# Head 0's output products moved into the second pair's last level, with a root of their own

## The diff under test

TensorE: head 0's first two output products are issued in the second pair's last level (step 8, where one keep-warm product was), the other two behind the solves of heads 2 and 3, in banks 4 and 5 instead of 0 to 3. The solves use banks 0 and 1 instead of 4 and 5. One keep-warm product behind the solves is gone. VectorE: head 0's mean square is taken in the level loop, its root and its four additions right behind the loop; head 1's mean square and the two low halves come after them. GpSimd: head 0's power is placed between head 3's sums, and heads 0 and 1 have a power each.

```diff
 # GpSimd
             for h in range(H):
                 pool.wait_ge(S["weighted"], 4 * h + 2)
                 after(pool, pool.tensor_tensor(branch[0][:, h], branch[0][:, h], branch[1][:, h], ALU.add), pool_step)
+                if h == 3:
+                    power_heads(2 * NT + 2, 0, 1)
                 pool.wait_ge(S["weighted"], 4 * h + 4)
...
-            power_heads(2 * NT + 2, 0, 2)
-            power_heads(2 * NT + 3, 2, 3)
-            power_heads(2 * NT + 4, 3, 4)
+            power_heads(2 * NT + 3, 1, 2)
+            power_heads(2 * NT + 4, 2, 3)
+            power_heads(2 * NT + 5, 3, 4)
 # TensorE
+            def out_projection(h, lo, hi):
+                pe.wait_ge(S["o_ready"], h + 1)
+                for t in range(lo, hi):
+                    n = h * NT + t
+                    b = n % 4 if h else 4 + t % 2
+                    if n >= 2 * NT:
+                        pe.wait_ge(S["x2_done"], n - 3)
+                    elif h == 0 and t >= 2:
+                        pe.wait_ge(S["x2_done"], t - 1)
+                    pe.matmul(bank[b][:, :], branch[0][:, h, t * P:(t + 1) * P], wod[:, h, :],
+                              start=True, stop=True).then_inc(S["m_done"], 1)
...
                 if step < 8:
                     weights_spread(step)
-                else:
+                if step == 8:
+                    pe.wait_ge(S["weighted"], 4 * H)
+                    pe.wait_ge(S["wod_scaled"], H)
+                    out_projection(0, 0, 2)
+                if step == 9:
                     pe.wait_ge(S["o_ready"], 2)
                     keep_warm(bank[7][:, :], 1)
             levels(0, between_first)
             levels(1, between_second)
-            pe.wait_ge(S["weighted"], 4 * H)
-            solved(2, 4)
-            solved(3, 5)
-            keep_warm(bank[7][:, :], 1)
+            solved(2, 0)
+            solved(3, 1)
+            out_projection(0, 2, NT)
             pe.wait_ge(S["o_ready"], 2)
             attended(2, 7)
-            pe.wait_ge(S["pow_wanted"], 2 * NT + 2)
+            pe.wait_ge(S["pow_wanted"], 2 * NT + 3)
             attended(3, 6)
-            pe.wait_ge(S["wod_scaled"], H)
...
-            out_projection(0, 0, NT)
+            pe.wait_ge(S["x2_done"], NT)
             square_sums(2, 4)
             out_projection(1, 0, 2)
             square_sums(3, 5)
 # ScalarE
-            keep_solved(2, 4)
-            keep_solved(3, 5)
+            keep_solved(2, 0)
+            keep_solved(3, 1)
 # VectorE
             for n in range(2 * NLV):
                 update(1, n // 2, n % 2)
                 if n in (3, 5):
                     add_attended(n // 2 - 1, 7)
                 if n < 2 * H:
                     weigh(n)
-            mean_square(0, 2, 6)
+                if n == 6:
+                    mean_square(0, 1, 6)
+            head_rsqrt(0, 1)
+            for t in range(NT):
+                add_projected(0, t)
+            mean_square(1, 2, 6)
 
             low(0, 0, 0)
             low(1, 0, 0)
             add_attended(2, 7)
-            head_rsqrt(0, 2)
+            head_rsqrt(1, 2)
             add_attended(3, 6)
-            for t in range(NT):
-                add_projected(0, t)
             mean_square(2, 3, 4)
```

More of the change, by code:

```diff
@@ L425, in _ @@
                                            ALU.mult).then_inc(S["lt_ready"], 1)
[L426 to L431, removed]
             def power_heads(n, lo, hi):
@@ L437, in power_heads @@
                                    ALU.pow).then_inc(S["pow_done"], 1)
-            power_heads(2 * NT + 2, 0, 2)
-            power_heads(2 * NT + 3, 2, 3)
-            power_heads(2 * NT + 4, 3, 4)
+            for h in range(H):
+                pool.wait_ge(S["weighted"], 4 * h + 2)
+                after(pool, pool.tensor_tensor(branch[0][:, h], branch[0][:, h], branch[1][:, h], ALU.add), pool_step)
+                if h == 3:
+                    power_heads(2 * NT + 2, 0, 1)
+                pool.wait_ge(S["weighted"], 4 * h + 4)
+                after(pool, pool.tensor_tensor(branch[2][:, h], branch[2][:, h], vP[:, h], ALU.add), pool_step)
+                pool.tensor_tensor(branch[0][:, h], branch[0][:, h], branch[2][:, h], ALU.add).then_inc(S["summed"], 1)
+            power_heads(2 * NT + 3, 1, 2)
+            power_heads(2 * NT + 4, 2, 3)
+            power_heads(2 * NT + 5, 3, 4)
             for p in range(NT // 2):
-                power(2 * NT + 5 + p, 2 * p, 2)
+                power(2 * NT + 6 + p, 2 * p, 2)
             pool.wait_ge(zeroed, 48)
@@ L809, in _ @@
             out_projection(3, 0, NT)
-            pe.wait_ge(S["pow_wanted"], 2 * NT + 4)
+            pe.wait_ge(S["pow_wanted"], 2 * NT + 5)
             keep_warm(bank[7][:, :], 5)
@@ L1502, in add_projected @@
                     dve.wait_ge(S["x2_done"], n - NT + 1)
-                dve.scalar_tensor_tensor(out=x[:, t, :], in0=bank[n % 4][:, :], scalar=orr[:, H * t + h:H * t + h + 1],
+                b = n % 4 if h else 4 + t % 2
+                dve.scalar_tensor_tensor(out=x[:, t, :], in0=bank[b][:, :], scalar=orr[:, H * t + h:H * t + h + 1],
                                          in1=x[:, t, :], op0=ALU.mult, op1=ALU.add).then_inc(S["x2_done"], 1)
+            for n in range(2 * NLV):
+                update(1, n // 2, n % 2)
+                if n in (3, 5):
+                    add_attended(n // 2 - 1, 7)
+                if n < 2 * H:
+                    weigh(n)
+                if n == 6:
[4 more added lines that the diff above has]
+            mean_square(1, 2, 6)
             low(0, 0, 0)
```

## The computation

```python
A = where(tri_strict, -(kbc @ kc.T), 0)      # per chunk
T = solve_triangular(I - A, I)               # by halves, 5 levels of doubling
u, w = T @ vc, T @ kbc
...                                          # delta_out from u and the masked q k products
o = p0 * local_s + p1 * local_m + p2 * local_l + p3 * delta_out + p4 * v_direct
o = o * rsqrt(mean(o * o, -1) + 1e-5) * norm_w        # per token and head
x = x + o.reshape(b, l, H * DV) @ Wo.T
```

## Where the time went without the edit

| | us |
|---|---|
| median of 3 runs | 488.44 |
| lowest, highest | 485.57, 488.8 |
| the profiled execution's own time | 488.29 |
| its span | 486.5 |
| TensorE (PE) busy | 445.5 (92%) |
| VectorE (DVE) busy | 317.7 (65%) |
| ScalarE (ACT) busy | 164.6 (34%) |
| GpSimd (POOL) busy | 78.7 (16%) |

### Its profile

The page is one execution under the profiler, slowest core; times in us unless marked ns, Lnnn a source line. Parts: engine busy times, 40 slices in busy tenths (PEclk is TensorE's granted clock), DMA queues, the critical chain, the costliest instruction groups (busy, mean ns, idle before and its releaser), DMA issues.

```text
span 486.5 us, 8118 instructions
## 1 busy us (share of the span) xinstructions
PE 445.5 (92%) x3154; PEld 290.7 (60%) x3154; DVE 317.7 (65%) x596; ACT 164.6 (34%) x208; POOL 78.7 (16%) x77
## 2 busy tenths in 40 slices
PE   1998889899998997899999979999998899999985
PEld 1962334335554574658776537886445688888862
DVE  5441134567993889998647874552214999999955
ACT  2001211255730010113233153204005788788730
POOL 2000000000004590001552110047200000000061
PEclk9998999999998599999978999999999999999998
DMA  8999916934040415006400020037607999999644
GB/s 323 427 427 424 428 58 248 294 76 98 1 172 14 130 49 159 3 1 259 177 3 0 2 86 0 1 120 234 231 1 292 371 398 381 384 420 385 240 113 167
DMA packets 17937, 92.41 MB, mean 190 GB/s; under 512 B 3424, under 2 KB 5104, under 8 KB 10736
## 3 DMA queue, kind: packets, MB, share of 16 engines
q1 hardware_dynamic: 14880, 78.82, 42.9%
q10 hardware_dynamic: 1488, 8.93, 5.3%
q0 software_dynamic: 1536, 4.20, 2.6%
HBM read 82.25 MB, written 12.08 MB: 194 GB/s over the span
## 4 chain that ended last, share of the span: by engine, by line
PE 75%; DVE 18%; issue 3%; ACT 2%; POOL 1%; DMA 1%; SPq 0%; DVEq 0%; ACTq 0%
PE bank L823 32%; PE bank L664 7%; PE bank L599 5%; PE bank L632 5%; PE bank L526 3%; PE bank L496 3%; PE bank L547 3%; PE bank L506 3%; DVE ring L1337 3%; DVE part L1337 3%; PE bank L648 2%; PE bank L800 1%; PE bank L649 1%; POOL small L415 1%; DVE ring L1426 1%
## 5 line engine op out<-in xcount | busy, mean ns | idle before, releaser
L599 PE MATMUL bank<-xnT,ring 128*128 128x512 f32 x96 | 43.2, 599 | 0.7 <-ACT xnT L962 0.7
L1337 DVE SCALAR_TENSOR_TENSOR part<-ring,cols,part 128x504 f32<-128x504 f32 (+13 forms) x64 | 42.6, 728 | 0.1
L664 PEld LDWEIGHTS bank<-ring 64*64 64x64 f32 x960 | 33.3, 140 | 14.2 <-issue 13.2
L664 PE MATMUL bank<-ring 64*64 64x64 f32 (+1 forms) x960 | 37.7, 231 | 2.9 <-issue 2.7
L632 PE MATMUL bank<-early,ring 128*32 128x512 f32 (+15 forms) x512 | 35.2, 422 | 1.4 <-DVE early L1360 1.4
L415 POOL TENSOR_TENSOR small<-small 128x1 f32<-128x1 f32 (+2 forms) x11 | 11.3, 1025 | 154.4 <-DVE small L1224 81.1
L1337 DVE SCALAR_TENSOR_TENSOR ring<-bank,cols,ring 128x504 f32<-128x504 f32 (+2 forms) x36 | 26.4, 734 | 12.6 <-ACT ring L1009 11.6
L599 PEld LDWEIGHTS bank<-xnT,ring 128*128 128x128 f32 x96 | 17.6, 190 | 20.9 <-issue 20.0
L632 PEld LDWEIGHTS bank<-early,ring 128*32 128x32 f32 x512 | 14.4, 114 | 18.2 <-issue 12.9
L1073 ACT ACTIVATE ring<-bank 128x256 f32<-128x256 f32 x20 | 7.7, 384 | 50.3 <-PE bank L664 49.9
L1115 ACT ACTIVATE rows<-bank 128x512 f32<-128x512 f32 x19 | 11.4, 599 | 36.0 <-PE bank L823 36.0
(11 more groups left out here) (245 smaller groups left out, 914.6 us busy)
## 6 DMA issues: line engine op xcount, KB each, us to landing
early<-wffn_in SPq DMA_DIRECT2D x21, 1024.0 KB, 8.1
ring<-ctxT_in SPq DMA_DIRECT2D x4, 2048.0 KB, 27.3
ring<-ctx_in SPq DMA_DIRECT2D x4, 2048.0 KB, 31.7
raw1b<-wffn_in SPq DMA_DIRECT2D x6, 1024.0 KB, 9.7
raw3b<-wffn_in SPq DMA_DIRECT2D x6, 1024.0 KB, 7.6
raw2b<-wffn_in SPq DMA_DIRECT2D x6, 1024.0 KB, 8.5
ring<-firw_in SPq DMA_DIRECT2D x4, 1024.0 KB, 5.2
xs<-zeros_in ACTq DMA_DIRECT2D x1, 3840.0 KB, 13.9
```

What stands on the lines that cost most here:

```text
L599: last = pe.matmul(bank[5 + g % 3][:, :], wqkv[:, j, c, h * P:(h + 1) * P], xnT[:, c, :], start=(c == 0), stop=(c == DC - 1))
L664: last = pe.matmul(dst[s, d], left[s, L * t:L * (t + 1)], right(s, t), start=True, stop=True)
L1337: return dve.scalar_tensor_tensor(out=d, in0=s, scalar=w, in1=d, op0=ALU.mult, op1=ALU.add)
```

## On the chip

| | before | after |
|---|---|---|
| median of 4 runs, us | 487.0 | 494.16 |
| lowest, highest | 485.08, 488.8 | 493.11, 495.7 |
| span of the profiled execution | 486.5 | 492.8 |

The account below looks back on a forecast made before the run. TensorE was taken to bound the kernel around the change, then VectorE. Low halves no longer hidden and the lengthened level outweigh 3.44 us gained: 488.4 + 3.6 = 492.0 us, lifted for clock risk to 492.5, range 488.5 to 497.5.

Parts of the forecast that it names:

- TensorE bounds this stretch: From the end of the second pair's levels to head 1's products, the chain of waits lies almost wholly on TensorE.
- the low halves cost nothing before: VectorE's two low halves, 2.28 us each at 257.5 to 262.0 us, ran beside TensorE's keep-warm products, solves and attention.
- puts them in the way of head 2's attended sum: After head 0's additions, 4.6 us of low halves no longer hide; head 1's first product starts near 271.5 instead of 267.9.
- the lengthened level: Second pair's last level: two output products replace a 1.92 us keep-warm product, costing 3.84 at half clock, 1.92 us more.
- The keep-warm product behind them: After the delayed level, full clock near 258.7 us shortens this product by about 0.9 us; solves start near 260.0.
- a clock that stays full over an idle stretch of about 5 us: Before head 1's first product TensorE idles about 5 us without its clock falling; everything behind shifts alike, to 492.0 us.
- A clock that falls: After TensorE's idle stretch, products double from 0.86 us, which could add 5 us; three chances in ten.
- The way to the other side: Denser output products restore full clock about 4 us early, giving back 2 us; low halves still block; about 488 us.

## Looking back

### Why the prediction was right, and where it was off

The main cause of the measured 1.0139: two 2.28 us low halves of weights now stand on VectorE between head 0's last addition and head 2's attended sum. With them moved up into an idle stretch of the level loop, the changed kernel took 487.21 us against 488.3 for the one before, ratio 0.9977 (0.9954 to 1.0001). The same move in the kernel before changed nothing that can be measured (0.9998, 0.9975 to 1.0021). The loss is a longer wait of TensorE, some 3.0 us by the traces, and the half clock that followed it, 2.4 us.

- That TensorE bounds this stretch and the low halves cost nothing before: right. In the kernel before VectorE still waited 0.87 us for TensorE after them, and moving them into the level loop there gave 0.9998.
- That the change puts them in the way of head 2's attended sum, its square, the column sums and head 1's products: right, step by step in the chain of waits. The low halves were foretold to end at 269.3 and ended at 269.3; this was partly luck, since the execution ran 0.85 us late ahead of the change; counted from the start of the last level's products they ended some 0.84 us earlier than foretold.
- The term that was mis-sized is the lengthened level. The solves were put 1.06 us later than before; counted from the start of the last level they came 0.46 us later (9.84 against 9.38). The two output products put into the last level cost 1.70 us more than the keep-warm product, near the 1.92 foretold. The keep-warm product behind them fell into full clock, as foretold (1.06 instead of 1.87 us, with 0.9 less expected), but so did the last level step, which was not (0.61 instead of 1.05). That is partly the luck of the execution: its half clock began 1.0 us earlier, counted from the last level, than the one of before, and lasted as long (about 10.3 us). Without the half clock later on, head 1's first product would have started 3.0 us later than before, not 3.6: it came 22.15 us after the last level's start instead of 18.34, and 0.79 of that is the half clock in the column sums ahead of it.
- That the likeliest case is a clock that stays full over an idle stretch of about 5 us: this is the step that failed. A clock that falls was given three chances in ten, and 5 us. TensorE was idle for 4.6 us, the clock was at half from about 268.8 to 275.6 us, and that cost 2.4 us by the trace. Keep-warm products in the idle stretch brought the ratio down to 1.0074 (1.0051 to 1.0096). So the case foretold as the less likely one came about, at half its price, and it carried the time from within 1% of before to beyond it; the most chance had been given to within 1%.
- The two errors have opposite signs, 0.6 us too much and 2.4 us too little: by the traces the stretch grew by 5.4 us where 3.6 had been foretold. That the time still came near the 492.5 us forecast is in part this offset. The remaining 0.85 us between the two executions lies ahead of the change, where single executions differ by up to 2.4 us.
- The way to the other side, a clock that comes back some 4 us earlier thanks to denser products: it did not. The granted clock in 256 to 260 us was 0.68 against 0.66 before.

For the clock the Trainium skill, "TensorE: Matmul & The Clock Gate", section "HAM oscillation — how this bites in real kernels", tells of a TensorE that falls to half clock when it waits between bursts and starts the next one cold. The trace agrees: TensorE was idle from 266.1 us on, the clock fell at 268.8, and the next burst ran at 0.50.

### What to carry to other kernels

Before work is moved up on an engine that runs its list in order, list what it overtakes: here four additions that wait for TensorE went ahead of 4.6 us of free work, and what had been hidden came to stand in front of the instruction that another engine waits for. Put such filler work where the engine is idle anyway (the level loop had 5.6 us), ahead of the first instruction that waits. And price every idle stretch of TensorE that a new order opens twice: once for its length and once for the clock behind it, which in these runs cost 2.4 us to more than 5 us for 4.6 us of idleness. The 2.4 are read from the changed kernel's trace. The more than 5 are the difference between 1.0202 and 1.0089, for a kernel with all of head 0's products behind the solves, without and with keep-warm products in the idle stretch.

### What the runs showed of the hardware

- After one and the same length of idle stretch (4.6 us) the clock stayed at half for 6.8 us in the changed kernel (268.8 to 275.6) and for 13.7 us (269.0 to 282.7) with all of head 0's products behind the solves, though by the records TensorE was busy again without a break from 270.7 and 271.9 us on. It had fallen 2.7 us after TensorE went idle in the one and 1.7 us after in the other. What sets the difference was not tried. In both, five keep-warm products kept the clock at 1.00.
- The clock also falls with TensorE fully busy: in the kernel before it fell near 248.4 us, with 64x64 products and products of 24 rows on it, and TensorE 4.00 of 4 us busy in 244 to 248 and in 248 to 252. In all seven kernels it fell there, between about 246.6 and 249.7 us, and stayed at half for 10.2 to 10.3 us. The records say busy, the clock says half.
- GpSimd's power of a 128x4 tile took 2.99 us while VectorE made a low half from two inputs in on-chip memory, and 1.01 us with the low halves moved away. The Trainium skill, "SBUF — State Buffer", section "Who interferes with whom", has such a two-input VectorE instruction contend with a GpSimd instruction that reads that memory, and calls the ports that they share an exclusive lock. The trace agrees in the size, 2.99 us being 1.01 and most of a 2.28 us low half. It cost nothing here, as the chain of waits does not pass through this power.
